# Filler matmuls between the first attention and the feed-forward left out

### What does this kernel compute?

```python
def _tc_rmsnorm(x, t, gw, gb, bw, bb):
    g = (t @ gw.T + gb)[:, None, :]
    b = (t @ bw.T + bb)[:, None, :]
    inv_rms = jax.lax.rsqrt(jnp.mean(x * x, axis=-1, keepdims=True) + EPS)
    return g * x * inv_rms + b

def _attention(x, Wq, Wk, Wv, Wo):
    ...
    p = jax.nn.softmax(attn, axis=-1)
    o = jnp.einsum('bhlm,bmhd->blhd', p, v).reshape(B, L, D)
    return o @ Wo.T

def _swiglu(x, gate_w, hid_w, out_w):
    return jax.nn.silu(x @ gate_w.T) * (x @ hid_w.T) @ out_w.T

x = x + _attention(_tc_rmsnorm(x, t, g1w, g1b, b1w, b1b), Wq, Wk, Wv, Wo)
return x + _swiglu(_tc_rmsnorm(x, t, g2w, g2b, b2w, b2b), gate_w, hid_w, out_w)
```

### What does the change do?

Five calls of the helper are left out, 4 + 4 + 4 + 9 + 4 = 25 matmuls of 128 x 512. All waits, all other instructions and their order stay as they were, and so do the two other calls of such a helper (five ahead of the routing logits, three in the routed part).

```diff
             weigh(STEPS - 1)
             pe.wait_ge(s["mlp_hi"], 3)
-            keep_warm(4, 5)
             sums(NG - 1)
-            keep_warm(4, 5)
             spread(1)
-            keep_warm(4, 5)
             output_a(1, range(NT))
             routing_weights()
-            keep_warm(9, 5)
 
             pe.wait_ge(s["xm_ready"], 2)
             transposes(hn_b, 0, "hTb_ps", "hn", 1, NT)
-            keep_warm(4, 5)
             for m in range(NM):
                 gate_hidden(m)
                 if m > 1:
```

### What does the profiler show before the change?

The page is one execution under the profiler, slowest core; times in us unless marked ns, Lnnn a source line. Parts: engine busy times, 40 slices in busy tenths (PEclk is TensorE's granted clock), DMA queues, the critical chain, the costliest instruction groups (busy, mean ns, idle before and its releaser), DMA issues. The chain is left out here.

```text
span 317.2 us, 5164 instructions; the slowest of 8 cores (311.6 to 317.2 us)
## 1 busy us (share of the span) xinstructions
PE 295.5 (93%) x1897; PEld 229.9 (72%) x1897; DVE 193.8 (61%) x460; ACT 169.2 (53%) x425; POOL 117.0 (37%) x79
## 2 busy tenths in 40 slices
PE   7699969998999999998999999698999999999994
PEld 5357745453557688887978887397897997898873
DVE  4649956877484663354587017928589357547552
ACT  3257756777871232223856225256984596484920
POOL 7253859000000240000264009144269659756200
PEclk9799968999999998899999999899999999999999
DMA  7963030000000940000000006514000000000002
GB/s 173 326 192 132 11 125 2 0 3 0 3 0 3 307 165 2 0 0 3 0 0 2 2 0 207 193 31 146 23 4 1 2 0 2 0 2 1 2 0 66
DMA packets 5288, 16.91 MB, mean 53 GB/s; under 512 B 512, under 2 KB 1920, under 8 KB 4880
## 3 DMA queue, kind: packets, MB, share of 16 engines
q1 hardware_dynamic: 4832, 13.45, 14.0%
q0 software_dynamic: 432, 3.15, 2.7%
HBM read 16.04 MB, written 0.52 MB: 52 GB/s over the span
## 5 line engine op out<-in xcount | busy, mean ns | idle before, releaser
L957 DVE TENSOR_REDUCE mtok<-ps 128x1 f32<-128x512 f32 x64 | 40.8, 685 | 12.7 <-PE ps L566 12.1
L382 ACT ACTIVATE p_t<-ps 128x512 f32<-128x512 f32 x64 | 34.3, 603 | 15.3 <-PE ps L592 15.2
L592 PE MATMUL ps<-stack_q,stack_k 128*128 128x512 f32 x64 | 26.1, 451 | 3.1 <-DMA stack_q<-mrow 2.8
L1460 ACT ACTIVATE p<-ps,fneg 128x129 f32<-128x129 f32 x64 | 22.6, 377 | 7.2 <-DVE fneg L1903 7.1
L566 PE MATMUL ps<-stack_k,stack_q 128*128 128x512 f32 x64 | 25.7, 434 | 0.6 <-DVE mtok L957 0.3
L592 PEld LDWEIGHTS ps<-stack_q,stack_k 128*128 128x128 f32 x64 | 12.5, 202 | 15.1 <-ACT p_t L382 9.9
L1383 POOL TENSOR_TENSOR p<-p,frec 128x1032 f32<-128x1032 f32 x7 | 13.4, 1911 | 26.6 <-DVE frec L1911 26.6
L1372 POOL TENSOR_TENSOR w_lo<-raw_second,w_hi 128x1024 fp32r<-128x1024 f32 x6 | 14.4, 2407 | 12.2 <-ACT w_hi L1408 12.2
L1853 DVE SCALAR_TENSOR_TENSOR not_after<-ps,logits,mask_b 128x512 bf16<-128x512 f32 (+3 forms) x32 | 15.5, 544 | 4.8 <-PE ps L1560 4.8
L1589 PE MATMUL ps<-xg_hi,w_hi 128*128 128x256 f32 (+1 forms) x64 | 18.2, 285 | 0.1
L1589 PE MATMUL ps<-xg_hi,w_lo 128*128 128x256 f32 (+1 forms) x64 | 17.7, 277 | 0.0
(11 more groups left out here) (309 smaller groups left out, 887.6 us busy)
## 6 DMA issues: line engine op xcount, KB each, us to landing
mlp_raw<-in_wm POOLq DMA_DIRECT2D x3, 1024.0 KB, 5.1
raw_first<-in_ws SPq DMA_DIRECT2D x6, 512.0 KB, 5.0
raw_second<-in_ws SPq DMA_DIRECT2D x6, 512.0 KB, 4.2
wall<-in_wc SPq DMA_DIRECT2D x1, 2120.0 KB, 12.1
wa<-in_wa SPq DMA_DIRECT2D x2, 512.0 KB, 8.9
wb_raw<-in_wb SPq DMA_DIRECT2D x1, 896.0 KB, 13.4
x<-in_x SPq DMA_DIRECT2D x1, 512.0 KB, 4.2
out<-x SPq DMA_DIRECT2D x4, 128.0 KB, 2.5
```

The costliest lines, as they stand in the source:

```text
L382: act.activation(p_t[:, step % 2, j, :], bank(later_bank(u)), ACT.Exp, scale=0.25)\
L592: pe.matmul(bank(later_bank(u)), stack_k[:, h // 2, kt * P:(kt + 1) * P], stack_q[:, h, :], start=True, stop=True).then_inc(s["st_ps"], 1)
L957: dve.tensor_reduce(mtok[:, c, column:column + 1], bank(u % 3), AX, ALU.max).then_inc(s["smax"], 1)
L1460: act.activation(p[:, u // 2, h, :], bank(2 * (u % 2) + a // 2)[:, (a % 2) * S1:(a % 2 + 1) * S1], ACT.Exp, bias=fneg[:, c:c + 1], accum_o ...
```

### How long did it take before?

| what | value |
|---|---|
| time, median of 3 runs | 318.27 us (317.31 to 318.51) |
| the profiled execution: its own time, its span | 318.99 us, 317.2 us (core 2; cores 311.6 to 317.2 us) |
| PE busy, share of the span | 295.5 us, 93% |
| DVE, ACT, POOL busy | 193.8, 169.2, 117.0 us |
| mean granted TensorE clock, die 0 and die 1 | 0.968, 0.978 |
| first and last of the 30 fillers of this helper | 96.2 us, 188.3 us |

### What did the forecast say?

Prediction: a ScalarE, VectorE and GpSimd chain sets the pace from 96 to 108 us, TensorE bounds what follows the products; -0.2 + 1.6 + 0.5 = +1.9 us gives 320.2 us, range 317.8 to 322.2 us.

### Faster or slower?

The edit cost 1.3% of the run time.

The kernel without the 25 fillers takes 322.36 us (median; the lowest execution 321.98 us) against 318.39 us before: ratio 1.0127, 95% interval 1.0104 to 1.0151. It is slower by 4.0 us, twice what was forecast, and the median lies just outside the range. Of its four executions one, at 333.96 us, ran in a slower state of the chip and is left out of the ratio; the others took 321.98, 322.09 and 322.63 us. The profiled execution took 321.98 us; its slowest core, core 4, spans 320.2 us.

What follows compares the result with a forecast made beforehand.

Steps and rivals of the forecast that it cites:

- the fillers lie in waits and cost almost nothing: Chain from 96 to 108 us: fillers sit in TensorE's waits; taking them away returns about 0.2 us.
- the clock falls without them, on most cores: Waits from 96 to 108 us: TensorE mostly idle, granted clock falls to half; TensorE-bound work carries the loss to the end.
- The loss of the output projection: If the clock falls before the projection, its 1.99 us grows by up to 1 us; half, 0.5 us, entered the sum.
- The loss of the feed-forward's first products: Products from about 108 us: 3.5 to 4.4 us at half clock lose 1.7 to 2.2, less about 0.4; +1.6 us.
- the earlier dip near 44 us: Dense matmuls from 44 us until some way into 48 to 50 us: about 4 us of work at half speed.
- The sum: Whole kernel: -0.2 fillers, +1.6 first products, +0.5 half of the projection's loss, +1.9 us, about 320.2 us.
- The rival that the remaining work keeps the clock up: Sums, spread, projection and transposes keep TensorE active enough: about 318.0 us; chance of a time within 0.5%: 0.36.
- each filler is worth a share: Experiments' rival, all filler places: equal share of about 4.5 us loss each; 13 back gives about 320.3 us; no chance given.

### Why was the prediction wrong on the size?

The main cause is TensorE's granted clock. Without the 25 fillers it falls from 2.4 to 1.2 GHz on all eight cores in the waits behind the first attention, and the work that the chain runs through pays for it: the stage from the last copy of heads to the end of the feed-forward takes 50.0 to 51.4 us instead of 46.5 us on cores that keep the clock, and the kernel 322.36 us instead of 318.39 us.

- **That the fillers lie in waits and cost almost nothing (about 0.2 us): right.** The softmax sums started 0.14 us behind the copy that they wait for instead of 0.29 us. With about half of the fillers in each place the stage was 46.2 to 46.3 us on the seven cores that kept the clock, against 46.5 us with all.
- **That the clock falls without them, on most cores, and TensorE-bound work carries the loss to the end: right, on all eight.** On the slowest core the granted clock was 1.00 in 98 to 100 us, fell inside 100 to 102 us and stayed at 0.50 until 114 to 116 us. The Trainium skill, page "TensorE: Matmul & The Clock Gate", section "Part 1: The HAM clock gate", says that the default state is throttled and that activity releases it. The trace agrees: the same chain with fillers stood at 1.00 throughout and dense products brought the clock back.
- **The loss of the output projection, priced at up to 1 us and halved as an even chance: this step failed.** The projection's eight matmuls took 3.78 us instead of 1.99 on the slowest core, 1.8 us more, and VectorE's residual sum waits for the last of them. All eight cores paid: from the start of the last copy of heads to the transposes of the normalised result they took 0.8 to 2.2 us longer, 1.7 us on the mean, where the sum held 0.5. At the lower level the whole projection took nearly twice its time, so 1.99 us had up to 2 us to lose, not 1. The fall also came ahead of it on six cores; on the two that lost least (0.8 and 1.1 us) it came inside it.
- **The transposes were left out of the sum.** At the lower level they took 1.94 us instead of 1.13, and from their start to the first feed-forward product seven cores took 2.7 us instead of 2.0.
- **The loss of the feed-forward's first products, 1.6 us: the right kind of loss, a little low.** From the first product to the end of the stage seven cores took 36.9 to 37.2 us instead of 34.9, which is 2.0 to 2.3 us more. The prediction read about 4 us of dense work at the lower level off the earlier dip near 44 us; but a mean of 0.60 in 48 to 50 us puts the return to 1.00 at about 49.6 us, so that stretch lasted 5.6 us. Without the fillers the products stood at 0.50 for 5.1 to 5.8 us on those seven cores and for 3.1 us on the slowest (worked out in the same way).
- **The sum.** On the slowest core the part up to the transposes gives 1.7, that from there to the first product 0.7 and the products 1.1 us, 3.5 us in all; on the other cores the three terms make 3.8 to 4.9 us, where +1.9 us had been forecast. The kernel's time moved by 4.0 us; it cannot be matched to the stage to a tenth, since the slowest core also carries dips of the clock elsewhere, which differ from core to core.
- **The rival that the remaining work keeps the clock up (318.0 us): wrong.** It leaned on a stretch where TensorE was busy 1.19 of 2 us at a clock of 1.00; on the slowest core it was busy 1.08 and 1.15 of 2 us between 98 and 102 us, and there the clock fell. With only the first three of the five filler calls back (12 fillers), the projection kept its speed and the clock still fell in the next wait: 320.81 us, ratio 1.0069. With only the last two back (13 fillers), the products kept their speed but the projection did not; on a core whose clock was still low, the nine fillers ahead of the transposes took 4.02 us instead of 2.33 us and held the transposes up: 322.46 us, ratio 1.0130, no better than with none. In the mean span of the eight cores the two kernels lose 2.2 and 3.2 us against 313.65 us before, together more than the 3.6 us lost with no filler at all; fillers that run at the low clock and outlast their wait are a loss of their own.
- **That each filler is worth a share, or that DMA traffic lowers the clock: both fall.** With about half of the fillers in all five places the time was 319.52 us, ratio 1.0018 (0.9991 to 1.0044), and the clock of each core stood at one level or the other. The clock fell on the slowest core in a stretch with a DMA share of 0.00 to 0.02, and before the change it stood at 1.00 with a DMA share of 0.87 to 1.02 on the slowest core.

### What carries over to other kernels?

Before matmuls that only fill a wait are taken out, look at what they hold: not their own time but the clock of everything that the chain runs through until dense work has brought it back, each piece at up to twice its time. Place fillers in every wait of a chain from the first one on; fillers that come after the clock has fallen can run at half speed and outlast the wait that they were meant to fill (4.02 us instead of 2.33 us for nine of them). In this chain about half of the fillers, spread over all five places, held the clock on seven of eight profiled cores; which dose is the least that does was not tried.

### What did the runs show of the hardware that was not expected?

The clock stayed low through a chain that was not idle: on core 4 after, PE was busy 2.00 of the 2 us from 102 to 104 us, with the projection, and the clock was still 0.50 from 110 to 112 us; with waits between such bursts it stayed down for about 14 us in all, and for 14 to 17 us on six of the others, where the prediction had taken a low stretch of about 4 us. One core shows a recovery in between: core 7 after stood at 1.00 from 106 to 108 us and at 0.50 again from 110 us on, and from the start of its transposes to the first product it took 2.1 us.

```profile
104.00:106.00 2.00, 2.00 (x10) 1.80 (x9) 0.95 (x3) 0.91 (x4) 0.00 (x0) 0.55 0.39 33
106.00:108.00 2.00, 0.26 (x3) 0.17 (x2) 0.85 (x6) 0.00 (x0) 1.01 (x1) 1.00 0.81 309
108.00:110.00 2.00, 1.34 (x8) 0.87 (x8) 1.27 (x6) 0.41 (x1) 0.00 (x0) 0.80 1.02 410
110.00:112.00 2.00, 1.49 (x4) 1.23 (x5) 1.97 (x3) 1.14 (x2) 0.00 (x0) 0.50 1.02 414
```

Cores of one execution with the same program differ by 9 us, and the clock at other places goes with it: cores 1 and 6 after (311.3 and 311.4 us) stood at 1.00 until the last copy of heads, which they reached at 90.1 and 90.3 us; the six others showed 0.50 to 0.57 in 12 to 15 us, five of them a second low stretch between 42 and 50 us, and reached that copy at 94.8 to 97.4 us. What sets off those dips was not tried. A stage of one core is therefore a sharper measure than a span.
